# Attention, convolution and scan in one kernel: the first stage's TensorE products in a new order, one-hot arrays made choice by choice, slot list taken with the third unit

## The diff under test

- The context's products of sequence b+1 are made one bank at a time between other work: query behind x_proj of sequence b, key behind dt_proj, in_proj's first bank ahead of the scores and its second behind them. In_proj's third and fourth banks are made among the turns of the softmax's weights of b+1 itself. Each waits for its own bank.
- Values 2 and 3 are turned between the first two and the last two energies.
- VectorE convolves channel blocks 0 and 1, then 2 and 3, with the first `add_x` between the taps of the second half; `select` of a sequence stands behind its step sizes and no longer behind the next softmax. The norms are released tile by tile.
- ScalarE's order follows; its logarithm waits for the first of two VectorE operations, not both, and writes into DT. It stands behind the copies of in_proj's first two banks.
- The loops of PE and ACT over the sequences are written out.
- Routing: row_hot and tile_hot are made for choice 0, then for choice 1, and TensorE sums choice 0 while choice 1 is made. The slot list is copied after unit 2 of the scan instead of unit 3.

```diff
@@ -520,7 +521,7 @@
                 if last:
-                    sp.wait_ge(qk_ready, B)
+                    sp.wait_ge(xin_ready, B * DC)
                     sp.wait_ge(bc_stored, 2 * DMA + DMA)
@@ -538,7 +539,7 @@
                                  xdb[i * RG + R:(i + 1) * RG, :]).then_inc(bc_stored, DMA)
-                sp.wait_ge(xn1_ready, b + 1)
+                sp.wait_ge(xn1_ready, (b + 1) * T)
                 sp.dma_start(xn_dram[ds(b * L, L), :].rearrange("(t p) d -> p t d", p=P),
@@ -763,7 +764,7 @@
             pool.wait_ge(dt_ready, B)
-            pool.wait_ge(hot_ready, 2)
+            pool.wait_ge(same_tile, TOP)
             for u in range(AHEAD):
@@ -847,41 +848,61 @@
             act.mul(negA[:], negA[:], -1.0).then_inc(small_ready, 1)
-            def copy_xin(b):
-                for c in range(DC):
+            def copy_xin(b, cs):
+                for c in cs:
                     act.wait_ge(xin_ready, b * DC + (c + 1))
                     act.copy(XP[:, c, TAPS - 1:], PS[c][:]).then_inc(xp_ready, 1)
+            def copy_qk(b):
+                for w in range(2):
+                    act.wait_ge(qk_ready, 2 * b + (w + 1))
+                    act.activation(QKT[:, w, :], PS[6 + w][:], ACT.Identity, bias=qkb[:, w:w + 1]).then_inc(qk_copied, 1)
             def copy_t(count, dst, i):
...
             def take_scores(b):
-                wait_apart(act, score_ready, b + 1)
-                act.copy(SC[:, ds(b * T, T), :], PS[6][:, 0:T * E].rearrange("p (t e) -> p t e", t=T)
+                act.wait_ge(score_ready, b + 1)
+                act.copy(SC[:, b * T:(b + 1) * T, :], PS[6][:, 0:T * E].rearrange("p (t e) -> p t e", t=T)
                          ).then_inc(score_copied, 1)
             def sequence_act(b, last):
-                act.wait_ge(qk_ready, b + 1)
-                for w in range(2):
-                    act.activation(QKT[:, w, :], PS[6 + w][:], ACT.Identity, bias=qkb[:, w:w + 1]).then_inc(qk_copied, 1)
-                for t in range(2):
+                def values(t):
                     copy_t(b * 12 + (t + 1), XNT[:, :, t * P:(t + 1) * P], t)
-                for t in range(T):
+                def weights(t):
+                    copy_t(b * 12 + (T + t + 1), ATT[:, :, t * P:(t + 1) * P], t)
+                def exp_e(t):
                     act.wait_ge(nneg_ready, b * T + (t + 1))
                     act.activation(PR[:, t, :], PS[6 + t % 2][:], ACT.Exp, bias=nneg[:, t:t + 1],
                                    accum_out=rsum[:, t:t + 1]).then_inc(exp_ready, 1)
-                for t in range(2, T):
-                    copy_t(b * 12 + (t + 1), XNT[:, :, t * P:(t + 1) * P], t)
-                for t in range(T):
-                    copy_t(b * 12 + (T + t + 1), ATT[:, :, t * P:(t + 1) * P], t)
+                values(0)
+                values(1)
+                exp_e(0)
+                exp_e(1)
+                values(2)
+                values(3)
+                exp_e(2)
+                exp_e(3)
+                weights(0)
+                weights(1)
+                copy_xin(b, (2,))
+                weights(2)
+                weights(3)
+                copy_xin(b, (3,))
                 act.wait_ge(xh_ready, b + 1)
...
                 act.copy(xdb[:], PS[0][0:XW, :]).then_inc(xd_copied, 1)
+                if not last:
+                    copy_qk(b + 1)
                 for t in range(T):
@@ -893,17 +914,15 @@
                     take_scores(b)
-                act.wait_ge(w_ready, b * 2 + 2)
-                act.activation(ZZ[:], XH[:], ACT.Ln).then_inc(ln_ready, 1)
-                if not last:
-                    copy_xin(b + 1)
+                    copy_xin(b + 1, (0, 1))
+                act.wait_ge(w_ready, b * 2 + 1)
+                act.activation(DT[:, b], XH[:], ACT.Ln).then_inc(ln_ready, 1)
             act.wait_ge(const_ready, 5)
-            copy_xin(0)
-            with act.Fori(0, B - 1) as b:
-                sequence_act(b, False)
-            sequence_act(B - 1, True)
+            copy_xin(0, (0, 1))
+            copy_qk(0)
+            for b in range(B):
+                sequence_act(b, b == B - 1)
             act.wait_ge(diff_ready, B)
@@ -1100,9 +1119,8 @@
                 for t in range(T):
-                    ins = dve.tensor_scalar(dst[:, t, :], src[:, t, :], mv[:, t, 0:1], rstd[:, t:t + 1],
-                                            ALU.subtract, ALU.mult)
-                ins.then_inc(done, 1)
+                    dve.tensor_scalar(dst[:, t, :], src[:, t, :], mv[:, t, 0:1], rstd[:, t:t + 1],
+                                      ALU.subtract, ALU.mult).then_inc(done, 1)
             def layernorm_x(b):
@@ -1129,20 +1147,25 @@
                         row_max(t + 2)
-            def convolve(b):
-                for c in range(DC):
+            def convolve(b, cs, between):
+                for c in cs:
                     dve.wait_ge(xp_ready, b * DC + (c + 1))
...
                 for j in range(TAPS - 1):
-                    for c in range(DC):
-                        if c == 0:
-                            step.wait()
+                    step.wait()
+                    if j == 1:
+                        between()
+                    for c in cs:
                         ins = dve.scalar_tensor_tensor(XH[:, c, :], XP[:, c, j:j + L], convW[:, c, j:j + 1],
...
                             step.mark(ins)
-                ins.then_inc(xh_ready, 1)
+                if cs[-1] == DC - 1:
+                    ins.then_inc(xh_ready, 1)
+                else:
+                    step.mark(ins)
             def positive_part(b):
@@ -1164,7 +1187,7 @@
                 step.wait()
-                step.mark(dve.tensor_tensor(DT[:, b], RL[:], ZZ[:], ALU.add))
+                step.mark(dve.tensor_tensor(DT[:, b], RL[:], DT[:, b], ALU.add))
                 step.wait()
@@ -1197,12 +1220,10 @@
                 softmax(b)
-                if b:
-                    select(b - 1)
-                convolve(b)
-                dve.wait_ge(x1_stored, b * DMA + DMA)
                 def add_x(t):
+                    if t == 0:
+                        dve.wait_ge(x1_stored, b * DMA + DMA)
                     dve.wait_ge(o_ready, b * T + (t + 1))
@@ -1210,7 +1231,8 @@
                     return dve.bn_stats(stats[:, t, :], X1A[:, t, :])
-                add_x(0)
+                convolve(b, (0, 1), lambda: None)
+                convolve(b, (2, 3), lambda: add_x(0))
                 add_x(1)
@@ -1225,6 +1247,7 @@
                     step_sizes(b)
+                    select(b)
             layernorm_x(0)
@@ -1274,15 +1297,15 @@
             step_sizes(B - 1)
-            dve.tensor_tensor(row_hot[:], iota_r[:].rearrange("p (o c) -> p o c", o=1).to_broadcast([P, TOP * NT, P]),
-                              rf[:].rearrange("p k (t o) -> p (k t) o", o=1).to_broadcast([P, TOP * NT, P]),
-                              ALU.is_equal).then_inc(hot_ready, 1)
             for k in range(TOP):
+                step.mark(dve.tensor_tensor(
+                    row_hot[:, k * NT:(k + 1) * NT], iota_r[:].rearrange("p (o c) -> p o c", o=1).to_broadcast([P, NT, P]),
+                    rf[:, k, :].rearrange("p (t o) -> p t o", o=1).to_broadcast([P, NT, P]), ALU.is_equal))
                 ins = dve.tensor_tensor(
                     tile_hot[:, k], iota_j[:].rearrange("p (o j) -> p o j", o=1).to_broadcast([P, NT, SLOT_TILES]),
                     jf[:, k, :].rearrange("p (t o) -> p t o", o=1).to_broadcast([P, NT, SLOT_TILES]), ALU.is_equal)
-            do(ins)
-            for k in range(TOP):
+                ins.then_inc(same_tile, 1)
+                dve.wait_ge(same_tile, k + 1)
                 dve.tensor_tensor(
@@ -1313,7 +1336,7 @@
                 read_out(0, u)
-                if u == HP - 1:
+                if u == HP - 2:
                     dve.wait_ge(slots_summed, 1)
@@ -1472,12 +1495,21 @@
             pe.wait_ge(set_c, len(setup))
-            def in_proj(b):
-                for c in range(DC):
-                    for k in range(CK):
-                        ins = pe.matmul(PS[c][:], inT[:, k, c * P:(c + 1) * P], ctxT[:, k, ds(b * L, L)],
-                                        start=(k == 0), stop=(k == CK - 1))
-                    ins.then_inc(xin_ready, 1)
+            def in_proj(b, c):
+                if b:
+                    pe.wait_ge(abs_ready, b * DC + (c + 1) - DC)
+                for k in range(CK):
+                    ins = pe.matmul(PS[c][:], inT[:, k, c * P:(c + 1) * P], ctxT[:, k, b * L:(b + 1) * L],
+                                    start=(k == 0), stop=(k == CK - 1))
+                ins.then_inc(xin_ready, 1)
+            def query_key(b, w):
+                if b:
+                    pe.wait_ge(x1_ready, b * T - 1 + w)
+                for k in range(CK):
+                    ins = pe.matmul(PS[6 + w][:], wqkT[:, w, k, :], ctxT[:, k, b * L:(b + 1) * L],
```

(74 more changed lines are left out.)

## The program it belongs to

```python
x = x + L0_xattn(layernorm(x), ctx)   # q, k = ctx Wq', ctx Wk'; attention = softmax(q k'); out = layernorm(x) @ attention
x = x + L0_ffn(layernorm(x))          # 16 experts, the best 2 of each token: silu(x gate) * (x up) @ down
x = x + L1_xattn(ctx, layernorm(x))   # in_proj, convolution of 4 taps, silu = u; x_proj -> dt_low, B, C
                                      # dt = softplus(dt_proj(dt_low)); scan state = state * exp(dt A) + dt u B; y = C state + D u
x = x + L1_ffn(layernorm(x))          # 8 experts, 2 of them for all tokens, width 2048
```

## Baseline

| what | before |
|---|---|
| median of 3 runs | 1578.93 us (1577.81 to 1580.59) |
| the profiled execution's own time | 1579.96 us |
| its span | 1578.2 us |
| TensorE matmul busy | 1379.5 us, 87% of the span |
| VectorE busy | 931.9 us, 59% |
| ScalarE busy | 708.9 us, 45% |
| GpSimd busy | 783.4 us, 50% |
| shares of the chain that ended last | PE 57%, DVE 20%, issue 9%, POOL 7%, ACT 5%, DMA 2% |

### One profiled run, no edit

One profiled execution on the slowest core, in us unless ns is written; L12 is line 12 of the kernel. 1 busy time (PEld: TensorE's weight loads), 2 busy tenths in 40 slices (PEclk: granted clock), 3 DMA queues, 4 the chain that ended last, 5 costly groups with the idle time before them and its releaser, 6 DMA issues.

```text
span 1578.2 us, 18797 instructions
## 1 busy us (share of the span) xinstructions
PE 1379.5 (87%) x6077; PEld 1022.7 (65%) x6077; DVE 931.9 (59%) x1188; ACT 708.9 (45%) x1303; POOL 783.4 (50%) x610
## 2 busy tenths in 40 slices
PE   6988872889988989885366999999999999999998
PEld 4544432666665666663365887878787887878786
DVE  2878777899999999996872233242414133241422
ACT  4435443466676766763243333333333333333332
POOL 0000001888888879885622444444544445444442
PEclk9899995699999999998556999999999999999999
DMA  4302352487897888764547800010001000010000
GB/s 110 109 28 80 108 187 86 169 289 252 273 309 246 278 285 275 247 189 162 174 171 275 295 14 0 0 67 1 13 0 40 27 13 0 0 53 0 0 0 27
DMA packets 78955, 191.47 MB, mean 121 GB/s; under 512 B 11544, under 2 KB 16440, under 8 KB 77872
## 3 DMA queue, kind: packets, MB, share of 16 engines
q1 hardware_dynamic: 65584, 157.19, 29.9%
q0 software_dynamic: 6400, 20.98, 4.2%
q10 hardware_dynamic: 6912, 12.59, 2.2%
HBM read 152.71 MB, written 38.01 MB: 121 GB/s over the span
## 4 chain that ended last, share of the span: by engine, by line
PE 57%; DVE 20%; issue 9%; POOL 7%; ACT 5%; DMA 2%; ACTq 0%; SPq 0%; DVEq 0%; POOLq 0%
PE decay L1723 22%; PE bank L1712 21%; DVE decay L1295 8%; POOL S L744 4%; DVE S L1304 3%; PE bank L1522 2%; PE decay L1478 2%; DVE XH L1141 1%; POOL Y L787 1%; PE bank L1542 1%; DMA Y<-expert_rows,pcol 1%; PE bank L1609 1%; PE bank L1582 1%; ACT decay L918 1%; PE bank L1485 1%
## 5 line engine op out<-in xcount | busy, mean ns | idle before, releaser
L1435 DVE CAST HFH<-HF 128x512 fp32r<-128x512 f32 x128 | 59.1, 462 | 496.2 <-ACT HF L1071 496.2
L835 POOL TENSOR_TENSOR W2L<-W2R,W2H 128x512 fp32r<-128x512 f32 x128 | 172.7, 1350 | 347.7 <-ACT W2H L1066 347.7
L744 POOL TENSOR_TENSOR S<-DTU,Bb 128x1024 f32<-128x1024 f32 x128 | 303.1, 2391 | 40.0 <-DVE tile_hot L1286 38.9
L1295 DVE TENSOR_TENSOR_SCAN decay<-decay,S 128x1024 f32<-128x1024 f32 x128 | 292.8, 2288 | 4.3 <-POOL S L744 2.4
L1712 PE MATMUL bank<-XSH,W1H 128*128 128x512 f32 x512 | 202.8, 396 | 4.2 <-POOL W1L L831 4.2
L1723 PE MATMUL decay<-W2H,HFH 128*128 128x512 f32 x512 | 200.5, 392 | 5.3 <-DVE HFL L1437 5.3
L1712 PE MATMUL bank<-XSH,W1L 128*128 128x512 f32 x512 | 202.8, 396 | 0.0
L1712 PE MATMUL bank<-XSL,W1H 128*128 128x512 f32 x512 | 202.3, 395 | 0.0
L1723 PE MATMUL decay<-W2L,HFH 128*128 128x512 f32 x512 | 199.9, 390 | 0.0
L1723 PE MATMUL decay<-W2H,HFL 128*128 128x512 f32 x512 | 199.7, 390 | 0.0
L831 POOL TENSOR_TENSOR W1L<-W1R,W1H 128x512 fp32r<-128x512 f32 x128 | 171.0, 1336 | 49.9 <-ACT W1H L1057 49.9
(11 more groups left out here) (214 smaller groups left out, 2079.7 us busy)
## 6 DMA issues: line engine op xcount, KB each, us to landing
WGU<-in_L_ffn_gate_w SPq DMA_DIRECT2D x48, 384.0 KB, 3.5
WGU<-in_L_ffn_up_w SPq DMA_DIRECT2D x48, 384.0 KB, 4.7
WD<-in_L_ffn_down_w SPq DMA_DIRECT2D x48, 384.0 KB, 4.6
Bb<-bc_rows SPq DMA_DIRECT2D x32, 512.0 KB, 6.5
Cb<-bc_rows SPq DMA_DIRECT2D x32, 512.0 KB, 8.1
expert_rows<-YT ACTq DMA_DIRECT2D x48, 256.0 KB, 4.4
W1R<-in_L_ffn_w SPq DMA_DIRECT2D x6, 1024.0 KB, 13.9
W2R<-in_L_ffn_w SPq DMA_DIRECT2D x6, 1024.0 KB, 14.1
```

What stands on the lines that cost most here:

```text
L744: pool.tensor_tensor(S[u % NP][:], DTU[:, ds(b, 1), c, :].to_broadcast([P, PAIR, L]), Bb[j][:], ALU.mult).then_inc(dbu_ready, 1)
L835: pool.tensor_tensor(W2L[f % 2][:], W2R[:, ds(e, 1), f, :].rearrange("p e d -> p (e d)"), W2H[f % 2][:].bitcast(F32), ALU.subtract).then_i ...
L1295: dve.tensor_tensor_scan(flat, flat, S[u % NP][:].rearrange("p i l -> p (i l)"), 0.0, ALU.mult, ALU.add).then_inc(scan_done, 1)
```

## Timing with the edit

Change in run time: -0.19%.

| | before | after |
|---|---|---|
| median of 20 runs each | 1577.26 us (1572.04 to 1580.61) | 1573.95 us (1568.98 to 1581.08) |
| ratio after / before | | 0.9981, 95% interval 0.9972 to 0.9990 |
| profiled execution's own time | 1579.96 us | 1575.32 us |
| its span | 1578.2 us | 1573.5 us |
| TensorE matmul, VectorE busy | 1379.5, 931.9 us | 1373.7, 933.0 us |

The medians differ by 3.3 us; forecast were 9 us. The next table cuts the first stage at the start of each sequence's x_proj, the first product behind the mix, and at GpSimd's first unit of the scan, where the part that the change touches is nearly over. All numbers are starts in timelines of profiled executions. The last three columns are differences of the first five.

A forecast was written before the change was run, and what follows sets the result against it. TensorE was taken to set a first-stage sequence's time, with VectorE capping the gain. Three later sequences (5 us), the first (1 us) and the stage's end (3 us) sum to 9 us: 1570 us, 1562 to 1577 for 8 in 10.

The forecast's parts named there:

- Each of the three middle sequences: First stage, sequences 2 to 4: each shorter by 1 to 2.5 us, three times about 5 us.
- the delay of VectorE's last step size: First stage, later sequences: last step size, at 140.5 before, ends some 3 to 4 us later.
- The choice of experts: VectorE, now ahead of the softmax: estimated 2 us; softmax starts near 146, 1 to 2 us later than before.
- The forecast's strongest way to end slower: Later softmax idles TensorE, clock falls during the mix: 2 to 3 us more per sequence, about 1583 us; chance of slower 0.07.
- The first sequence: First stage, first sequence: gains about 1 us, as half of in_proj leaves its head and fills a gap.
- In_proj's halved head: First sequence: half of in_proj leaves the head and fills a gap, for about 1 us.
- The end of the stage: End of the first stage: turns and logarithm start earlier, about 3 us together.
- The norm released tile by tile: End of the first stage: norms released one by one let the turns start 1.5 to 2 us earlier.
- The logarithm, counted at 1 us: End of the first stage: logarithm, before behind both VectorE operations, starts about 1 us earlier relative to them.
- The routing part: Routing: one-hot arrays keep their total work, scan starts as before after them; the earlier slot list gives nothing.

## Afterwards

### Why the prediction was wrong

The main cause of the measured outcome: in the changed kernel ScalarE's logarithm stands behind the copy of an in_proj bank that TensorE often makes at half clock, and TensorE then idles for 6.5 us and comes back at the lower clock. That lengthened the three middle sequences by 5.1 us together and ate most of what the rest had won, 6.0 us in the first sequence and 2.3 us at the end of the stage. The three add up to a gain of 3.2 us against a second profile of the kernel before, and the medians say 3.3. With the logarithm moved ahead of the copies the kernel took 1568.17 us, with the idle gap filled by unused products 1563.51 us, with both 1561.55 us, against 1573.95 us for the kernel after and 1577.26 us for the kernel before.

**Each of the three middle sequences would be 1 to 2.5 us shorter, 5 us together: the step that failed.** They took 57.9, 57.9 and 54.7 us, where the two profiles of before have 56.7, 56.8, 55.2 and 55.1, 55.0, 55.2. The term that was too small is the delay of VectorE's last step size. The forecast named what would cause it (the logarithm behind two copies, the norm turned behind the query and key products) and put it at 3 to 4 us, and the softmax 1 to 2 us later than before. Counted from x_proj, the step size came 6.2 us later and the softmax 4.2 us. The bank that the copy waits for took 3.43 us and not 1.9, and VectorE waited 3.48 us for the logarithm. With the logarithm ahead of the copies the step size came 2.8 us later than in before, and with the logarithm in its place but the banks at the full clock 3.0 us: the size holds only where the slow bank does not count. The choice of experts, which now stands ahead of the softmax, took 1.9 us where 2 were forecast; no run moved it back. In its sum the forecast put the 6.5 us in which TensorE had no work at nothing, and also the clock of 0.50 behind them, at which two energies took 3.78 in place of 1.98 us.

Both sizes were isolated: 3.6 us between two sequences of the same program with in_proj's banks fast and slow, and 1.5 us between two kernels' sequences with fast banks and the energies fast or slow. The sequences of the changed kernel that had their in_proj banks at the full clock took 54.2 and 54.7 us. That is 2.0 to 2.5 us under the 56.7 that the forecast counted from, as it described, but only 0.4 to 0.9 us under the 55.1 of the second profile. What made the clock fall on in_proj in some executions and not in others stays open.

**The forecast's strongest way to end slower** was a late softmax, an idle TensorE and a lower clock, at 2 to 3 us a sequence. The idle time and the lower clock behind it came in all three sequences, and the softmax at some 33 us behind x_proj in two of them, which took 2.8 us more than the 55.1 of the second profile. The low clock fell on in_proj and the energies, not on the mix, which ran through in 13.90 us without the wait, as the forecast had said.

**The baseline was one profile.** Two of its three sequences held a slow stretch (scores of 6.04 and 4.84 us, in place of 3.75 to 4.18 in the second profile), and the softmax of the one that the forecast read began 28.6 us behind x_proj, where the second profile has 27.0 for the same sequence. The second profile has slow stretches too, in_proj of 10.06 us in its last sequence among them, but no sequence over 55.2 us. So the first profile's 56.7 us was 1.6 us too much to count gains from.

**The first sequence: 1 us forecast, 6.0 us measured.** Its mix started at 39.27 in place of 45.14. In_proj's halved head was counted at 1 us, but the products at the head fell from 7.13 to 3.70 us. Missed was that values 2 and 3, turned and copied between the energies, no longer stand ahead of the weights' turns. That move alone, in the kernel before, started the mix 2.7 us earlier and was then held up by the convolution for 2.05 us: median 1576.39 us, no gain. The changed kernel cuts the convolution in two and its mix ran through; that the cut is the reason was not tested by itself. That the change came out faster at all is owed to this sequence: with 1 us here, as forecast, the three parts would add up to 1.8 us slower.

**The end of the stage: 3 us forecast, 1.8 to 2.3 us measured.** From the last x_proj to GpSimd's first unit it took 42.3 us, against 44.1 and 44.6. The norm released tile by tile, counted at 1.5 to 2 us, gave nothing: dt_proj, ending at 228.88, released the turns, and the scores start 8.6 us behind x_proj in both. The logarithm, counted at 1 us, gave 1.2: it ran beside VectorE's second operation and is no longer on the chain, and from the end of the scores to GpSimd's first unit it took 30.0 us in place of 31.2. The rest, 0.4 to 1.0 us, was not forecast: the scores took 3.76 us, against 4.20 and 4.76 in the two profiles of before. With the gap filled they took 5.24 us in a kernel whose end is otherwise the same, so this part cannot be counted on.

**The routing part: nothing forecast, nothing found.** With it put back the kernel took 1575.20 us, with an interval that overlaps that of after, and GpSimd's first unit started at 265.64 against 265.77. The traces show no gain; the times do not exclude one or two microseconds.

### What to carry to other kernels

When work is moved to fill gaps, follow each moved product to the engine that empties its bank: a copy that nobody needs soon must not stand ahead of a function that the slowest chain waits for. Price products near an idle stretch at both clock levels (1.9 and 3.4 to 3.8 us for one bank or two energies here), and ask of each idle time of TensorE what the products behind it will cost. Take two profiles of the kernel before whenever the forecast is a few microseconds: here two differed by 2.7 us at the start of the scan, nearly as much as the change won.

### What the hardware showed that was not expected

- The clock of a stretch differs between executions and between turns of the same code: in_proj's first bank of a sequence took 1.98 us in one turn and 3.30 to 3.68 us in others, with the same 1.3 us of idle time just ahead of it. In the case of 3.30 us TensorE had been busy 8.27 of the 10 us before, at a granted clock of 1.00. No run shows the reason.
- Unused products in the gap, 5.32 us of work in each of three sequences, went with a median 10.4 us lower. The energies behind the gap account for some 1.5 us a sequence. Much of the rest is that in_proj's banks ran at the full clock in five of six cases of the profiled execution, and that is not shown to be the products' doing: two of the banks were fast before any had run, and with the logarithm moved as well four of six were slow or partly slow, as many as in the changed kernel without the fill.
- Changing ScalarE's table for the logarithm cost 1.28 us, and the function started right behind it (in the third sequence of the changed kernel the load began at 133.99 and ended at 135.27, the logarithm began at 135.28). The Trainium skill's page "ScalarE: Activation LUTs", section "What ACT_TABLE_LOAD costs", measures the load at 1283 ns, which agrees, and adds 1380 ns of drain to a switch; no such time stands between the two here, nor ahead of the load, which began 0.02 us behind the copy before it.
